# A decoder layer on one core: own order for the first steps, one sequence for the last two tiles, paired banks from block 7

**Trace summary.** One profiled execution on the slowest core, in us unless ns is written; L12 is line 12 of the kernel. 1 busy time (PEld: TensorE's weight loads), 2 busy tenths in 40 slices (PEclk: granted clock), 3 DMA queues, 4 the chain that ended last, 5 costly groups with the idle time before them and its releaser, 6 DMA issues.

```text
span 452.1 us, 11453 instructions
## 1 busy us (share of the span) xinstructions
PE 357.0 (79%) x3700; PEld 286.9 (63%) x3700; DVE 298.1 (66%) x1058; ACT 223.8 (50%) x570; POOL 180.1 (40%) x275
## 2 busy tenths in 40 slices
PE   1557788999999999999998998765787677999200
PEld 1446666888887888888887776553675455787100
DVE  3264425678889888888887876655674655777283
ACT  2103354576586677667667666654233123444015
POOL 6211112144555564465435323512234424555462
PEclk9898889999999999999999999897588889999755
DMA  7654444753764654454443212302314623342394
GB/s 181 209 153 137 91 98 134 193 151 110 186 162 117 179 118 127 127 108 124 129 115 87 60 36 49 72 0 75 107 46 169 199 76 101 120 127 90 87 342 150
DMA packets 97482, 55.87 MB, mean 124 GB/s; under 512 B 71055, under 2 KB 90896, under 8 KB 97297
## 3 DMA queue, kind: packets, MB, share of 16 engines
q1 hardware_dynamic: 94016, 46.68, 39.6%
q0 software_dynamic: 3408, 8.46, 5.2%
HBM read 31.82 MB, written 24.22 MB: 124 GB/s over the span
## 4 chain that ended last, share of the span: by engine, by line
PE 40%; issue 24%; POOL 15%; DVE 9%; DMA 8%; ACT 3%; SPq 1%; POOLq 0%; ACTq 0%
PE SS L462 3%; DMA xT_in<-xT_dram 3%; POOL d_rows L1242 2%; PE X L462 2%; PE SS L790 2%; PE X L504 2%; PE SS L463 2%; PE SS L464 2%; POOL wgu_lo L1220 2%; PE SS L765 2%; PE SS L664 2%; PE X L463 2%; DMA d_attn<-attn_g 2%; PE X L544 2%; PE X L464 1%
## 5 line engine op out<-in xcount | busy, mean ns | idle before, releaser
L1286 POOL DMA_INDIRECT d_y<-y_sb,xb x39 | 38.2, 980 | 48.9 <-DVE y_sb L1621 46.8
L953 ACT ACTIVATE arena<-SS 128x512 f32<-128x512 f32 x64 | 34.2, 590 | 29.4 <-PE SS L664 29.4
L1487 DVE TENSOR_REDUCE m_pad<-SS 128x4 f32<-128x512 f32 x64 | 39.7, 683 | 11.9 <-PE SS L589 11.9
L462 PE MATMUL X<-wqkv_hi,xT_hi 128*128 128x512 f32 (+1 forms) x64 | 25.2, 394 | 13.8 <-DVE wqkv_lo L1541 9.2
L946 ACT ACTIVATE ex<-SS 128x512 f32<-128x512 f32 x56 | 28.9, 603 | 8.1 <-PE SS L535 8.1
L1227 POOL TENSOR_TENSOR rstd<-ve,neg_half 128x1 f32<-128x1 f32 x15 | 8.3, 553 | 56.8 <-DVE nm L1429 56.8
L462 PE MATMUL SS<-wgu_hi,xbT_hi 128*128 x58 | 21.5, 370 | 6.7 <-DVE hid L1614 4.6
L1610 DVE SCALAR_TENSOR_TENSOR gt<-th,SS 128x128 f32<-128x128 f32 x29 | 8.3, 287 | 23.9 <-ACT th L1055 23.9
L462 PEld LDWEIGHTS X<-wqkv_hi,xT_hi 128*128 128x128 f32 x64 | 13.5, 212 | 16.2 <-issue 9.2
L1476 DVE TENSOR_SCALAR ex<-ex,ex_top 128x512 f32<-128x512 f32 x52 | 22.2, 486 | 2.4 <-ACT ex L946 2.4
L463 PE MATMUL X<-wqkv_lo,xT_hi 128*128 128x512 f32 (+1 forms) x64 | 23.6, 368 | 0.0
(11 more groups left out here) (279 smaller groups left out, 1137.1 us busy)
## 6 DMA issues: line engine op xcount, KB each, us to landing
d_qkv<-arena SPq DMA_DIRECT2D x16, 512.0 KB, 3.8
arena<-d_qkv SPq DMA_DIRECT2D x16, 512.0 KB, 3.3
xb<-d_rows SPq DMA_DIRECT2D x39, 130.0 KB, 2.1
y_all<-d_y SPq DMA_DIRECT2D x16, 256.0 KB, 6.2
d_rows<-zero_rows SPq DMA_DIRECT2D x8, 260.0 KB
xT_in<-xT_dram SPq DMA_DIRECT2D x16, 128.0 KB, 3.4
x_in<-x_dram SPq DMA_DIRECT2D x16, 128.0 KB, 2.8
ctxT_in<-ctxT_dram SPq DMA_DIRECT2D x16, 128.0 KB, 2.0
```

Of the source, the lines that this page charges most:

```text
L462: nc.tensor.matmul(o, a_hi, w_hi, start=(c == 0), stop=False)
L953: nc.scalar.activation(p_s[:, b], SS[b][:], ACT.Exp, scale=SCALE).then_inc(p_exped, 1)
L1286: nc.gpsimd.indirect_dma_start(d_y, bass.IndirectOffsetOnAxis(ap=xb[n % NXB][:, D:D + 1].bitcast(U32), axis=0), y_sb[n % NY][:], None, bou ...
L1487: nc.vector.tensor_reduce(m_pad[:, b, T8:T8 + 4], SS[b][:].rearrange("p (i s) -> p i s", i=4), AX, ALU.max).then_inc(s_maxed, 1)
```

**Old kernel.**

| | before |
|---|---|
| time, median of 3 | 456.43 us (453.63 to 457.9) |
| profiled execution: time, span | 454.17 us, 452.1 us |
| TensorE, VectorE, ScalarE, GpSimd busy | 357.0, 298.1, 223.8, 180.1 us |
| mean granted TensorE clock | 0.907 |

**Reference program.**

```python
x = _layernorm(x + self_attention(x, wq, wk, wv, wo, inv_freq))      # 16 tiles of 128 tokens, 16 heads of 16
x = _layernorm(x + cross_attention(x, ctx_2048, mask, Wq, Wk, Wv, Wo, biases, gamma, beta, residual_scale))
# the mixture of experts: 8 experts, 2 for each token
scores = jnp.einsum('btd,de->bte', x, router_w)
routing_weights, routing_idx = jax.lax.top_k(jax.nn.softmax(scores, axis=-1), 2)
...
gate = jnp.einsum('bted,edf->btef', dispatched, gate_proj)
up = jnp.einsum('bted,edf->btef', dispatched, up_proj)
act = jax.nn.silu(gate) * up
expert_out = jnp.einsum('btef,efd->bted', act, down_proj)
x = _layernorm(x + jnp.einsum('bted,bte->btd', expert_out, combine_weights))
```

**Modification.** Steps 1 to 4 get a function of their own on each engine, with another order; wqkv is loaded, split and used in two halves; the second tile's input is asked for ahead of the biases and weights. The three last steps (one tile's work each, with blocks 0 to 10 between) become one sequence for the last two tiles with blocks 0 to 6 between; from block 7 on the blocks take SS and X by turns. The zero rows are 128 behind each expert's last row, counted over all 16 tiles, instead of 256 counted over 15, and the last tile's scatter no longer waits for them.

```diff
+PAIRED = 7
-        zero_rows = sb("zero_rows", [P, 2, RW])
+        zero_rows = sb("zero_rows", [P, RW])
...
         def banks(n):
-            return SS if n < WAVE or n % 2 == 0 else X
+            return SS if n < PAIRED or n % 2 == 0 else X
         def last_there(n):
-            return n - 1 if n < WAVE else n - 2
+            return n - 1 if n <= PAIRED else n - 2
...
# SyncE
-            sp.dma_start(wqkv_in, wqkv).then_inc(l_qkv, 16)
+            for c in range(KC):
+                sp.dma_start(wqkv_in[:, c], wqkv[:, c]).then_inc(l_qkv[c], 16)
...
+            sp.wait_ge(xT_split, 2)
+            sp.dma_start(xT_in[:], xT[1]).then_inc(xT_loaded, 16)
...
-            sp.wait_ge(t_tail, 2)
+            for i in range(NXB, NXB + 2):
+                load_block(i)
+            sp.wait_ge(t_tail, 3)
             for e in range(E):
...
-                sp.dma_start(d_rows[bass.ds(at, 2 * P)].rearrange("(p t) w -> p t w", t=2), zero_rows[:]
-                             ).then_inc(tailed, 16)
+                sp.dma_start(d_rows[bass.ds(at, P)], zero_rows[:]).then_inc(tailed, 16)
...
# TensorE (waits left out); first_step stands for step in steps 1 to 4
+            def first_step(j):
+                self_scores()
+                self_values(tA)
+                qk_projected()
+                self_values_turned()
+                maxima_turned()
+                [attn turned]; wo_projected(tB)
+                self_scores_turned()
+                v_projected()
+                qk_turned()
+                kv2_projected(tB); x1_turned(tB)
+                cross_scores(tC)
+                q2_projected(tB)
...
-                elif tC is not None:
-                    values(tD) ... blk(0) ... blk(1) ... counted(tF) ; blk(2)
-                elif tD is not None:
-                    values(tD) ... blk(3) ... blk(4) ... blk(5) ... counted(tF) ; blk(6) ... blk(7)
-                else:
-                    x2_turned(tF) ; blk(8) ; routed(tF) ; blk(9) ; counted(tF) ...
+            def last_tiles():
+                a, b, c = B - 3, B - 2, B - 1
+                count_matmul(X[3], KNOWN)
+                values(b); x2_turned(a); cross_scores(c); cu_turned(b)
+                routed(a); ctx_turned(b); wo2_projected(b)
+                values(c); cu_turned(c)
+                counted(a)
+                blk(0)
+                ctx_turned(c); wo2_projected(c); x2_turned(b)
+                blk(1)
+                routed(b)
+                blk(2)
+                counted(b); x2_turned(c)
+                blk(3)
+                routed(c)
+                blk(4)
+                counted(c)
+                blk(5)
+                count_matmul(X[1], B)
+                blk(6)
...
# GpSimd
-                    if tF == B - 1:
-                        pool.wait_ge(tailed, 16 * E + 16)
...
+            def last_tiles():
+                a, b, c = B - 3, B - 2, B - 1
+                row_copy(a); delta_rstd(b); r2_rstd(b); rows_scattered(a)
+                delta_rstd(c); row_copy(b); r2_rstd(c); rows_scattered(b)
+                block_scatter(0)
+                row_copy(c)
+                block_scatter(1)
+                rows_scattered(c)
...
# VectorE
+            def last_tiles():
+                a, b, c = B - 3, B - 2, B - 1
+                first_table()
+                ctx_scaled(b); router_max(a); clips(c); chosen(a)
+                delta(b); ctx_scaled(c); r2_done_here(b); rows_placed(a)
+                blk(0); delta(c); blk(1)
+                router_max(b); r2_done_here(c); chosen(b)
+                blk(2); rows_placed(b); blk(3)
+                router_max(c); taken_blocks(); chosen(c)
+                blk(4); rows_placed(c)
+                blk(5); tail_places(); blk(6); blk(7)
+                last_table()
```

More of the change, by code:

```diff
@@ L421, in load_block @@
                 sp.dma_start(xb[i % NXB][:], d_rows[bass.ds(row, P)]).then_inc(xb_loaded[i % NXB], 16)
-            for j in range(-1, LATE + 1):
+            step(-1)
+            step(0)
+            for j in range(1, 5):
+                first_step(j)
+            for j in range(5, LATE + 1):
                 step(j)
@@ new lines, in self_scores @@
+            def self_scores():
+                for b in range(NB):
+                    nc.tensor.matmul(SS[b][:], alike_r[QR * b:QR * b + T8], unlike_r[QR * b:QR * b + T8],
+                                     start=True, stop=False, tile_position=(QR * b, 0))
+                for c in range(KC):
+                    for r in range(2):
+                        for b in range(NB):
+                            at = P * (2 * c + r)
+                            ins = nc.tensor.matmul(SS[b][:, at:at + P], qTs[QR * b:QR * b + QR, r, c],
+                                                   kTs[QR * b:QR * b + QR, c], start=False,
+                                                   stop=(c == KC - 1 and r == 1),
+                                                   tile_position=(QR * b, 0))
+                            if c == KC - 1 and r == 1:
+                                ins.then_inc(s_done, 1)
@@ new lines, in qk_turned, with self_values @@
+            def qk_turned():
+                for m in range(4):
+                    ins = nc.tensor.transpose(X[3][:, P * m:P * m + P], qk_g[:, P * m:P * m + P], ident[:])
+                ins.then_inc(tqk_done, 1)
+            def self_values(t):
+                for s in range(SG):
+                    for i in range(GH):
+                        g = GH * s + i
+                        b, at = g % 8 // 2, P * (g // 8 * 2 + g % 2)
+                        ins = nc.tensor.matmul(X[3][CW * i:CW * i + CW, P * s:P * s + P],
+                                               qkv_g[t % 3][:, g, 2 * HD:4 * HD], p_s[:, b, at:at + P],
+                                               start=True, stop=True, tile_position=(0, CW * i))
+                ins.then_inc(avs_done, 1)
@@ new lines, in self_values_turned, with first_step @@
+            def self_values_turned():
+                for s in range(SG):
+                    ins = nc.tensor.transpose(X[0][:, P * s:P * s + P], avT[:, s], ident[:])
+                ins.then_inc(ts_done, 1)
+            def first_step(j):
+                tN, tP, tQ, tA, tB, tC, tD, tF = tiles(j)
+                pe.wait_ge(qTs_out, tQ + 1)
+                hold(pe, p_exped, NB * tQ)
+                self_scores()
+                if tA is not None:
+                    pe.wait_ge(p_exped, NB * tA + NB)
+                    pe.wait_ge(qTs_out, j)
+                    self_values(tA)
+                pe.wait_ge(xT_split, 2 * tN + 2)
+                hold(pe, v2_out, count(j, 3))
+                pe.wait_ge(qk_out, tN)
+                qk_projected()
+                if tA is not None:
+                    pe.wait_ge(avT_out, tA + 1)
+                    hold(pe, x1T_out, count(j, 3))
+                    if tA == 0:
+                        pe.wait_ge(c_bo, 1)
+                    self_values_turned()
+                pe.wait_ge(s_maxed, NB * tQ + NB)
+                pe.wait_ge(qTs_out, j)
+                maxima_turned()
+                if tB is not None:
+                    pe.wait_ge(attn_loaded, 16 * tB + 16)
+                    hold(pe, qT_out, tB)
+                    for c in range(KC):
+                        ins = nc.tensor.transpose(X[1][:, D + P * c:D + P * c + P], attn[:, P * c:P * c + P], ident[:])
+                    ins.then_inc(attnT_done, 1)
+                    pe.wait_ge(attnT_out, tB + 1)
+                    wo_projected(tB)
+                pe.wait_ge(corrected, tQ + 1)
+                self_scores_turned()
+                pe.wait_ge(v_out, tN)
+                v_projected()
+                pe.wait_ge(qk_rowed, tP + 1)
+                pe.wait_ge(v_out, tN + 1)
+                qk_turned()
+                if tB is not None:
+                    pe.wait_ge(ctxT_loaded, 16 * tB + 16)
+                    pe.wait_ge(qk_out, tN + 1)
+                    kv2_projected(tB)
+                    pe.wait_ge(x1_done, tB + 1)
+                    pe.wait_ge(attn_g_out, tA + 1)
+                    x1_turned(tB)
+                if tC is not None:
+                    pe.wait_ge(kT_out, tC + 1)
+                    pe.wait_ge(qT_out, tC + 1)
+                    pe.wait_ge(p_exped, NB * tQ + NB)
+                    cross_scores(tC)
+                if tB is not None:
+                    pe.wait_ge(x1T_out, tB + 1)
+                    pe.wait_ge(r1_done, tB + 1)
+                    q2_projected(tB)
@@ L743, in _ @@
             ins.then_inc(c_bvwo, 1)
[L744 to L750, removed]
+            first_step(2)
+            first_step(3)
+            first_step(4)
             pe.wait_ge(c_v1, 3)
@@ new lines, in late @@
+                pe.wait_ge(attn_loaded, 16 * tB + 16)
+                pe.wait_ge(x1T_out, tB)
+                attn_turned(tB)
+                pe.wait_ge(attnT_out, tB + 1)
+                pe.wait_ge(qT_out, tB)
```

(231 more changed lines are left out.)

672 lines of the change are left out of this document (296 added, 376 removed).

**Estimate beforehand.** TensorE's order was taken to decide around the tail, waiting for each tile's router chain and each block's bank. Gains 5.5 + 9 + 2 + 1 + 5 = 22.5 us, less 1.5 for new waits, gave 21 us: 435.5 us, between 425 and 447.

**After the run.** The edit saved 4.1% of the run time.

| | before | after |
|---|---|---|
| time, median of 4 | 457.16 us (453.63 to 458.67) | 434.24 us (431.99 to 434.48) |
| profiled execution: time, span | 454.17, 452.1 us | 434.48, 432.7 us |
| TensorE, VectorE, ScalarE, GpSimd busy | 357.0, 298.1, 223.8, 180.1 us | 348.7, 295.3, 224.3, 179.7 us |
| mean granted TensorE clock | 0.907 | 0.922 |

The paired ratio is 0.9591, with a 95% interval of 0.9531 to 0.9651: faster by 3.5 to 4.7%. The medians lie 22.9 us apart, which is a ratio of 0.950 and just outside that interval; the profiled spans lie 19.4 us apart. So the gain is known only to lie between some 16 and 23 us.

A forecast was written before the change was run, and what follows sets the result against it.

The forecast's parts named there:

- The banks: Both bank sets from block 7: blocks 11 to 18 gain 8 x 0.69 = 5.5 us, blocks 7 to 10 another 1 us.
- The order: Last two tiles in one sequence, blocks in their waits: 9 of 12.0 us waits back, 2 us from denser TensorE feeding.
- taken off 1.5 us: Allowance for new waits anywhere, subtracted from the summed gain of 22.5 us to give 21 us.
- The head: Steps 1 to 4: values turned early hide the attention's 5.9 us trip through memory once, worth 5 us.
- The way to the other side: Block 0 behind the last tiles' chain, clock staying half: blocks some 10 us later, 462 us; slower by over 1%: 0.06.
- The zero rows: Smaller zero rows in the tail: claimed to lie off the path, with no gain counted.

**Why the time came out as forecast, and one step did not.**

The forecast was 435.5 us (425 to 447), 21 us less; measured were 434.24 us, 22.9 us less by the medians and 4.1% (18.7 us) by the paired ratio. The outcome has three causes of like size, and each reaches the end. The second set of PSUM banks from block 7 on gives about 9 us. The new order of the last two tiles gives 8.7 us alone. The new head gives 5.4 us alone, and 4.8 us are lost when it alone is put back. The largest is the banks: from block 7 to the last block the kernel after took 59.46 us, the same kernel with the second set only from block 19 took 68.51 us. That the sum came so close is partly luck: the banks were forecast about 2.5 us too small and the order 2.3 us too large, and these misses cancel.

**The banks, forecast 5.5 + 1 = 6.5 us: right mechanism, too small.** With one set of banks the gate and up projection of the next block waits until VectorE has read the last one's result: block after block starts 2.45 us apart, with TensorE idle 5.0 us in a stretch of 17.15 us, all of it in this wait. With two sets it is idle 0.2 us in 12.36. The 8 free blocks (11 to 18) gave 5.8 us, from block 11 to 19 (19.60 to 13.83 us), as forecast, and blocks 7 to 10 gave 1.0 us (13.33 to 12.36, from block 7 to 11). The term left out is 2.3 us behind block 19 (35.58 to 33.27): pairing begins with two blocks at the old pace, and these are now among blocks 7 to 9. One of the two may be due to the new code, which makes the first block on the second set wait for its neighbour on the first; no run changed this alone. Counted from the outset as 12 blocks moved from 2.46 to 1.77 us, the estimate is 12 x 0.69 = 8.3 us. Beside it stands a rule of the Trainium skill, page "PSUM — Partial Sum Buffer", section "PSUM bank collisions raise a hardware error": semaphores have to guard PSUM by the bank and quadrant and not by the address. No run here tests it.

**The order, forecast 9 us of waits and 2 us of clock: the sum nearly right, the split wrong. This is the step that failed.** The step said that of the 12.0 us in which TensorE waited for the rank count and for transposes 9 would come back. With the order alone changed (and the smaller zero rows, which came with it) only 3.6 us of the 12.0 did: the rank count's wait fell from 9.2 to 5.4 us and the other rose from 2.8 to 3.0. Another 3.5 us of wait for block 0's rows went, and others came, for which the forecast had taken off 1.5 us: projections behind VectorE's reads of the one set of banks rose from 3.9 to 7.7 us, and two new waits in the last tiles' cross-attention took 1.7 us. All in all TensorE's idle time up to block 19 fell by 2.6 us. Its busy time for the same work fell by 6.0 us (55.74 to 49.74), as it ran less at half clock: 1.7 us of this ahead of block 7, 4.3 us from there to block 19, where the old order still had waits of the last tile between the blocks. One such wait was tested. In the kernel before 0.54 us busy between 309 and 313 us had been followed by half clock (0.50 to 0.52) until 331 us. With that wait filled by eight useless matmuls, and nothing else changed, the clock stayed at 1.00 until 331 us and the kernel took 2.2 us less (ratio 0.9947, 0.9909 to 0.9985). So the clock is shown to be a cause, worth about 2 us at that wait with the added matmuls' own time in it; the rest of the 6.0 us is what one pair of traces says, and it does not come every time: a third kernel, with the new order and head but paired only from block 19, was busy 57.36 us over the same blocks. The medians of the executions bear the sum out: 8.7 us (4 to 13 by the ratio's interval), where the two terms had said 11.

**The head, forecast 5 us: right size, half the mechanism.** The step said that a trip of the attention through memory, 5.9 us on the chain of waits, would be hidden once. In fact TensorE stood only 2.31 us for it, and the next 6.1 us ran at a clock of 0.50 to 0.54. With the head alone changed both were gone: this step took 13.9 us instead of 18.7, and the next, with more matmuls in it, 1.2 us more. So the step was worth more than its wait, by a clock that the forecast had not counted at the head; that the wait caused the half clock is read from the order of events and not tested here. Another 1.9 us were won ahead of the scores of step 1, where the forecast had no term: a projection (with a wait of 1.62 us in front of it) now stands behind these scores, and 0.6 us of the gain go back in that step. The halved loads and splits show no gain there: the first tile's queries were ready at 24.44 us instead of 23.00.

**The way to the other side, block 0 later:** it was real and small. With the order alone block 0 began 3.2 us later, and block 7 was 2.7 us earlier all the same (342.56 to 339.86). The 10 us and the lasting half clock did not come. The 462 us named for it are more than its terms give: without the 11 us of waits and clock, and with blocks 10 us later, the forecast's own sum makes about 456 us.

**The zero rows, forecast off the path:** no run changed them alone. In the trace after no transpose waited for a block's load.

The three parts sum to 5.4 + 8.7 + 9.1 = 23.2 us against 22.9 by the medians; the paired ratio's interval reaches from 16 to 21 us, so that some of each may be shared is left open. In one combination it was not a plain sum: on top of the new order, with pairing only from block 19, the new head was worth 1.5 us by the medians (446.85 to 445.31) and not 5. Ahead of block 7 the code of the kernel with both (445.31 us) is that of the kernel after, and yet in its profiled execution TensorE was busy 34.9 us there instead of 28.6, at a mean clock of 0.62 and 0.68 in the two stretches instead of 0.79 and 0.85. Why is left open.

**What to carry to other kernels.**

When a resource is doubled for a run of blocks, count every block that changes pace and the blocks that the switch itself costs, not only those that run alone. When waits of TensorE are to be filled, price two things apart, the idle time and the half clock that follows it: in one pair of traces matmuls brought forward into the waits won more by the clock (6.0 us) than by the waits (2.6 us). But look where the half clock goes: a wait filled in the kernel after only put it off by some 7 us, and no gain was shown. A trip on the chain of waits is worth the idle time that it ends and the half clock behind it, not its own length.

**What the runs showed of the hardware.**

- TensorE at 0.54 us busy in 4 us was followed by 18 us at half clock (1.2 of 2.4 GHz) in which it was 84% busy (15.05 of 18 us); filled to 2.62 us in the same 4 us, it was followed by 1.00. The Trainium skill, page "TensorE: Matmul & The Clock Gate", section "What's actually happening", says that the clock gate goes by how busy TensorE has been of late; the fall behind the wait, and its absence when the wait is filled, agree.
- The same wait of 2.8 us ahead of the rank count was followed by 0.50 in the kernel after (301.3 to 307 us) and by 1.00 in the kernel before (304 to 309 us). In the kernel before with the wait ahead of block 0 filled, whose code up to there is that of the kernel before, the same stretch had 0.69. A shorter wait, 2.31 us in front of the attention at the head, was followed by 0.54 and 0.50 for 6.1 us. So what a wait does to the clock is not fixed by its length, and executions of one kernel differ: the kernel with the second set of banks only from block 19 took 440.23 us at a mean clock of 0.933 and 446.92 us at 0.907.
- A first projection that started 2.8 us earlier (6.45 against 9.24 us) did not bring its tile's rows earlier: GpSimd's copy of them came at 22.56 us against 21.30. The store and the load through memory now followed the weights' loads in SyncE's queue more closely, which may be the reason; no run tests it. The store was asked for at 12.81 us and the load at 19.20 (6.4 us later), before at 13.93 and 17.77 (3.8 us).
